# A one-cell clear on GpSimd between two gathers of a graph network kernel

**Trace summary.** How to read it: one execution, slowest core, us unless ns; L and a number is a source line. 1 busy time by engine, 2 the same in 40 slices (tenths; PEclk the granted TensorE clock), 3 DMA queues, 4 the chain that set the end, 5 groups by cost and what they waited for, 6 DMA issues and landing times. The chain is left out here.

```text
span 4581.8 us, 80094 instructions
## 1 busy us (share of the span) xinstructions
PE 3587.0 (78%) x13488; PEld 2271.3 (50%) x13489; DVE 2861.9 (62%) x6307; ACT 1602.4 (35%) x5256; POOL 3215.7 (70%) x3280
## 2 busy tenths in 40 slices
PE   5877777777877877778888888885878888888883
PEld 3444444444443333346566656664556566566662
DVE  4033333333333333349888888887478888888886
ACT  1300000000000000026666666663156666666661
POOL 0077777774777777758888888884068888888881
PEclk9978888888677787779999999998989999999997
DMA  4344444443333333345555555552155555555560
GB/s 148 141 134 132 122 132 123 131 123 104 114 114 118 114 118 114 118 124 173 170 172 170 170 169 171 170 172 77 78 157 170 168 169 170 169 169 171 170 171 28
DMA packets 245247, 644.93 MB, mean 141 GB/s; under 512 B 62392, under 2 KB 102614, under 8 KB 239990
## 3 DMA queue, kind: packets, MB, share of 16 engines
q0 software_dynamic: 176128, 541.37, 40.8%
q1 hardware_dynamic: 60990, 76.21, 5.0%
q10 hardware_dynamic: 7992, 26.02, 1.5%
HBM read 575.94 MB, written 67.44 MB: 140 GB/s over the span
## 5 line engine op out<-in xcount | busy, mean ns | idle before, releaser
L1002 POOL DMA_INDIRECT c_rows<-table,c_index x1368 | 1308.0, 956 | 601.4 <-issue 306.7
L1086 PE MATMUL bank<-c_rows,c_onehot 128*128 128x256 f32 x2736 | 1078.8, 506 | 415.4 <-DMA c_rows<-table,c_index 311.5
L1086 PEld LDWEIGHTS bank<-c_rows,c_onehot 128*128 128x128 f32 x2736 | 543.3, 233 | 949.7 <-DMA c_rows<-table,c_index 438.9
L885 POOL DMA_INDIRECT t1a_rows<-table,t1a_index x688 | 701.7, 1020 | 363.2 <-ACT t1a_index L867 199.4
L1030 DVE TENSOR_TENSOR OWN<-OWN,bank 128x256 f32 x684 | 288.1, 421 | 1032.9 <-PE bank L1086 990.1
L885 POOL DMA_INDIRECT t0a_rows<-table,t0a_index x688 | 697.2, 1013 | 209.9 <-issue 124.0
L1355 PE MATMUL bank<-t0a_weighted,t0a_onehot 128*128 128x288 f32 x1376 | 400.3, 414 | 22.7 <-DVE t0a_weighted L1293 20.9
L1355 PE MATMUL bank<-t1a_weighted,t1a_onehot 128*128 128x288 f32 x1376 | 400.2, 414 | 21.2 <-DVE t1a_weighted L1293 18.7
L1326 PE MATMUL bank<-OWN,t0a_turned_onehot 128*128 x1376 | 376.4, 397 | 30.9 <-issue 23.7
L1326 PE MATMUL bank<-OWN,t1a_turned_onehot 128*128 x1376 | 375.1, 395 | 31.4 <-issue 24.3
L1287 DVE TENSOR_TENSOR t_AGG<-t_AGG,bank 128x288 f32 x688 | 306.3, 445 | 5.7 <-POOL t_AGG L1229 3.5
(11 more groups left out here) (299 smaller groups left out, 5452.2 us busy)
## 6 DMA issues: line engine op xcount, KB each, us to landing
c_rows<-table,c_index POOLq DMA_INDIRECT x1368, 2.8
table<-p_stage ACTq DMA_DIRECT2D x20, 1024.0 KB, 3.9
table<-c_stage SPq DMA_DIRECT2D x20, 1024.0 KB, 4.4
t0a_resets<-step_resets SPq DMA_DIRECT2D x344, 32.1 KB
t1a_resets<-step_resets SPq DMA_DIRECT2D x344, 32.1 KB
t0a_rows<-table,t0a_index POOLq DMA_INDIRECT x688, 3.6
t1a_rows<-table,t1a_index POOLq DMA_INDIRECT x688, 3.6
table<-c_stage SPq DMA_DIRECT2D x20, 512.0 KB, 3.2
```

Source lines behind the costliest of these rows:

```text
L885: nc.gpsimd.indirect_dma_start(out=rows[:, U.slot, u, 0:width], out_offset=None, in_=table, in_offset=bass.IndirectOffsetOnAxis(ap=index_n ...
L1002: nc.gpsimd.indirect_dma_start(out=rows[:, U.slot, u, :], out_offset=None, in_=table, in_offset=bass.IndirectOffsetOnAxis(ap=index_now[:, ...
L1086: last = nc.tensor.matmul(bank[U.r % 2][:, 0:D], onehot[:, U.slot, u, :], rows[:, U.slot, u, :], start=(u == 0), stop=(u == STEPS - 1))
```

**Timings so far.**

- time, median of 3 runs: 4588.68 us (4584.68 to 4591.88)
- the profiled execution: 4583.55 us, span 4581.8 us
- TensorE busy: 3587.0 us (78%)
- VectorE busy: 2861.9 us (62%)
- ScalarE busy: 1602.4 us (35%)
- GpSimd busy: 3215.7 us (70%), 3280 instructions
- queue of the gathers: 541.37 MB, 40.8% of the 16 engines' span
- chain that ended last: only the final layer norm, under 1% of the span

**Computes.**

```python
def _rgcn_layer(x, W, self_w, b, src, dst, edge_type, num_nodes):
    xW = jnp.einsum('ni,rio->rno', x, W)
    msg = xW[edge_type, src]
    agg = jax.ops.segment_sum(msg, dst, num_segments=num_nodes)
    return agg + x @ self_w + b
...
def _hgt_layer(x, Wk, Wq, Wv, Wa, Watt, Wmsg, pri, skip, src, dst, etype):
    ...
    k_e, q_e, v_e = (k[src], q[dst], v[src])
    is0 = (etype == 0)[:, None, None]
    kw = jnp.where(is0, jnp.einsum('ehd,hdf->ehf', k_e, Watt[:, 0]), jnp.einsum('ehd,hdf->ehf', k_e, Watt[:, 1]))
    m = jnp.where(is0, jnp.einsum('ehd,hdf->ehf', v_e, Wmsg[:, 0]), jnp.einsum('ehd,hdf->ehf', v_e, Wmsg[:, 1]))
    a = (kw * q_e).sum(-1) * pri[:, etype].T / np.float32(np.sqrt(D))
    amax = jax.ops.segment_max(a, dst, num_segments=n)
    ea = jnp.exp(a - amax[dst])
    att = ea / jax.ops.segment_sum(ea, dst, num_segments=n)[dst]
    h = jax.ops.segment_sum(m * att[:, :, None], dst, num_segments=n).reshape(n, H * D)
    h = h @ Wa
    alpha = jax.nn.sigmoid(skip)
    return h * alpha + x * (1.0 - alpha)
...
x = _layernorm(x + _L0_gnn_ref(...), axis=-1)    # two _rgcn_layer, relu between
x = _layernorm(x + _L1_gnn_ref(...), axis=-1)    # two _hgt_layer
```

**Patch.** A tile of one cell per partition (one per step in the convolutions) that nothing reads is added, with a semaphore. In a convolution GpSimd clears a cell of it before every gather, and in attention before the second gather of a group. At the start of a group the queue waits until the clears of the groups before it are done. Gathers, scalings and all other engines' programs stay as they are.

```diff
-        def gather_rows(pool, pace, index_now, index_ready, table, rows, width, arrived, freed,
+        def gather_rows(pool, pace, spacer, spaced, index_now, index_ready, table, rows, width, arrived, freed,
                         afterwards=None, late=0):
...
                 pool.wait_ge(index_ready, U.n + 1)
                 if not U.fixed or U.n >= RING:
                     pool.wait_ge(freed, U.n - RING + 1)
+                need(pool, spaced, U.n)
                 nc.gpsimd.sem_inc(pace, 1)
                 for u in range(STEPS):
+                    if u:
+                        nc.gpsimd.memset(spacer[:, 0:1], 0.0).then_inc(spaced, 1)
                     nc.gpsimd.indirect_dma_start(
                         out=rows[:, U.slot, u, 0:width], out_offset=None, in_=table,
                         in_offset=bass.IndirectOffsetOnAxis(ap=index_now[:, U.slot, u:u + 1], axis=0)
...
+                spacer, spaced = t("spacer", [P, STEPS]), s("spaced")
...
                         pool.wait_ge(index_ready, U.n + 1)
                         if not U.fixed or U.n >= CONV_RING:
                             pool.wait_ge(summed, U.n - CONV_RING + 1)
+                        need(pool, spaced, U.n * STEPS)
                         nc.gpsimd.sem_inc(pace, 1)
                         for u in range(STEPS):
+                            nc.gpsimd.memset(spacer[:, u:u + 1], 0.0).then_inc(spaced, 1)
                             nc.gpsimd.indirect_dma_start(
                                 out=rows[:, U.slot, u, :], out_offset=None, in_=table,
...
+                spacer, spaced = t("spacer", [P, 1]), s("spaced")
...
-                    gather_rows(pool, pace, index_now, index_ready, table2, rows, 2 * D,
+                    gather_rows(pool, pace, spacer, spaced, index_now, index_ready, table2, rows, 2 * D,
                                 arrived, messages_ready, scale_down, late=SCALE_LAG)
```

**Outcome.** The kernel needs nearly the same time, 0.36% more.

With the clears the kernel takes 4603.59 us (median of 7 runs, 4601.07 to 4607.39), beside 4587.21 us for the kernel before (7 runs, 4583.92 to 4591.88). The ratio is 1.0036, 95% interval 1.0024 to 1.0048: slower by 16.4 us, where 45 us had been forecast. The profiled execution took 4606.08 us with a span of 4604.4 us, and the one before was among the quicker of its kernel, so the two traces differ by 22.6 us, more than the kernels do.

What follows compares the result with a forecast made beforehand. GpSimd's queue was taken to set the pace in convolutions and attention. Losses of 43, 24 and 34 us made 101 us, halved to about 45 us, for a forecast of 4634 us, between 4530 and 4740.

Steps and rivals of the forecast that it cites:

- The direction: Whole kernel: slower given a chance of 0.54, within 0.2% 0.15, faster 0.31.
- GpSimd sets the pace of the convolutions: Convolutions: GpSimd's queue sets the pace, 1.40 us per gather over 1368 gathers, some 200 us being true waits on other engines.
- A clear costs 0.035 us on balance: Each clear: 0.02 + 0.105 - 0.09 = 0.035 us lost, making 43 us in the convolutions and 24 us in attention.
- VectorE makes a clear 0.05 us dearer in attention: Attention: VectorE interferes, so each of 688 clears loses 0.05 us more, which is 34 us.
- Half of the loss is taken up elsewhere: Sum of 101 us halved to about 45 us: TensorE and VectorE nearly full in attention, the queue's waits shrink.
- The other side, a gain of 0.02 us or more at each place, 4518 us: All 2056 places: next gather prepared during the clear, gaining 0.02 us, or 0.035 us with steadier groups; faster had chance 0.31.

**Why the prediction had the direction and not the size.**

**The main cause.** The change is 16.4 us slower (4603.59 us against 4587.21 us) because of 12 gaps of about 1.15 us in which GpSimd starts no gather. They come 96 gathers apart, at the 114th to the 594th gather of both convolutions, add 11.5 us in the trace of the changed kernel, and are absent before the change. The queue that issues the gathers stops for about 1 us at the same places before the change (3.5 us between two groups there, 2.5 us elsewhere), but it is 12 gathers ahead of them and the stop stays hidden; with the clears it is one gather ahead and the stop shows. This last step is read from the traces of eleven kernels; no run changed how far the queue is ahead by other means than clears. The pace of the convolutions is GpSimd's, so a gap there is not made up: two kernels timed on one chip, one with clears before all gathers but 3 of the 72 of the loop and with the 12 gaps, one with clears before those 3 only and with no gap, took 1733.5 us and 1721.3 us for the two convolutions, and as whole kernels 1.0033 and 1.0000 times the kernel before. Five kernels with the gaps came out at 1.0023 to 1.0036, and all without them in the convolutions at 0.9998 to 1.0000. With the interval of the result (11 to 22 us) the 11.5 us may be the whole of it; what the 5 us that are left of the median would be, no run tells.

**The direction.** Slower was right, but by luck: it was forecast from a steady cost of every clear, which is not there, and came from 12 stops that the prediction did not have.

**GpSimd sets the pace of the convolutions.** Right. Twelve gaps that are 1 us too long came out as 12 us of the two stages.

**A clear costs 0.035 us on balance.** Wrong, and this is the step that failed: 43 us were expected of it in the convolutions and 24 us in attention, and the steady cost measured is none. With it went a term that was put at nothing: that a clear keeps the queue from running ahead. The balance was taken from places where a scaling of 0.7 to 1.1 us stands before a gather: the gather then starts 0.16 us later and takes 0.99 us, and the scaling had started 0.02 us after the gather before it. Behind a clear the gather starts after 0.19 us but takes 0.95 us as ever, and the clear starts with the end of the gather before. So the sum is 0.12 + 0.19 + 0.95 = 1.26 us by rounded rows, beside 0.30 + 0.95 = 1.25 us, and by the start times the steady gathers come every 1.250 us with clears and without. The clear fits into the 0.30 us that lie between two gathers anyway. What is left in the convolutions, 11.5 us of gaps, is 0.008 us for each of the 1368 clears.

**VectorE makes a clear 0.05 us dearer in attention.** Wrong. The scaling does range from 0.68 to 1.17 us there, but a clear takes 117 ns in attention and 118 ns in the convolutions. With the clears in attention alone the kernel took 4599.02 us beside 4600.1 us, ratio 0.9998 (0.9989 to 1.0007). The 6 us that each attention layer had more in the first two traces were a difference between runs: without clears the first attention layer took from 1117.8 to 1130.0 us in one trace or another. Two gaps a layer appear with the clears in attention too, and the timing shows no loss from them; why they cost nothing was not tried.

**Half of the loss is taken up elsewhere.** Half of 101 us is 50 us and not the 45 us that were put down. The halving made the forecast look nearer than its terms were, and since the steady loss is not there, its reason could not be seen at work.

**The other side, a gain of 0.02 us or more at each place, 4518 us.** It had the queue prepare the next gather during the clear. The clear and the 0.19 us behind it fill the 0.30 us and no more, and the queue, 12 gathers ahead without clears, is one ahead with them.

**What does not make the gaps.** Not the clear in front of a gather: with that clear left out at just these gathers they stay, as 1.32 us between two gathers. Not the added semaphore or wait: with plain increments in place of the clears the kernel took 0.9999 times the time before, with no gap. Nor the count of instructions, 82408 with gaps and without. Nor, by the trace of the changed kernel, the loading of instructions: at 11 of the 12 gaps the nearest such transfer starts 3 us or more away.

**What stays open.** What the queue does when it stops, and why every 96 gathers, no run here shows. The gaps need clears at more than one gather in four of the convolution's loop; at one in two they are all there. Where the border lies, and why one in four has none, is open too: with one in four the queue is 1 or 2 gathers ahead in the loop, and so it is in one of the two kernels with one in two. Nothing of the gathers' data movement stands in these rows: Perfetto Trace Analysis in the Trainium skill, section "DMA Instruction — SWDGE (GPSIMD)", says that the interval shown for such a DMA ends when its last descriptor is written, and not when the data has moved. The profile of before is in line with that, with 0.956 us busy and 2.8 us to landing. That the stops have to do with room for descriptors would be a guess.

**What to carry to other kernels.**

Do not price a short filler instruction by the gaps around a long one: ask first whether it fits into the issue time that stands between two instructions anyway, and then look for what it does once in a hundred times, since here the mean of a group (955 ns against 956) and the usual period hid all of the loss. Ask also how far a queue runs ahead of its engine, and whether the filler ends that: stops that the lead had hidden then show. The longest wait of a line beside its count and sum shows such rare gaps at once. When the rare event is found, take away what seems to cause it in just those places and put it in those places alone; here both trials refuted the obvious cause while they confirmed what the gaps cost.

**What the runs showed of the hardware that was not expected.**

- A clear of one cell per partition between two gathers on GpSimd costs nothing in the steady state: 0.12 us and 0.19 us in place of 0.30 us, with the period at 1.250 us in both.
- Without clears GpSimd's queue is 12 gathers ahead in the loop of a convolution, in the median; with a clear before every gather or every second one it is 1 ahead. At a clear before one gather in 24 it falls from 10 to 12 ahead to 1: it does not go past a clear until the gathers issued earlier are done.
- In the convolutions this queue stops for about 1 us every 96 gathers, with clears or without (3.4 to 3.7 us between the increments of two groups in place of 2.5 us, and 4.1 us where plain increments stand between the gathers). With clears before half or more of the gathers these gathers start about 1 us late (gaps of 0.97 to 1.36 us in place of 0.19 or 0.30 us), at the same gathers for 684, 1326 and 1368 clears; with clears before a quarter of them, none does. In attention, with a clear before every second gather, two gathers of a layer start late, 392 apart.
- The first of these gaps, with clears, is before the 114th gather of the stage in all four stages, though the code ahead of the loop holds 108 gathers in a convolution and 16 in attention.
